# Dots of all feature pairs: two samples per matmul instead of one, in a fused embedding and perceptron kernel

### What is the reference?

```python
e = jnp.stack([tbl_0[ids[:, 0]], ..., tbl_25[ids[:, 25]]], axis=1)      # (2048, 26, 128)
combined = jnp.concatenate([dense[:, None, :], e], axis=1)              # (2048, 27, 128)
z = jnp.einsum('bfd,bgd->bfg', combined, combined)[:, iu, ju]           # 351 pairs, iu < ju
h = jnp.concatenate([z, dense], axis=1)
h = jnp.maximum(h @ W_top1 + b_top1, 0.0)                               # 512
h = jnp.maximum(h @ W_top2 + b_top2, 0.0)                               # 256
y = h @ W_top3                                                          # 1
```

### What was edited?

All pairs of tiles now do the dots as the last one did: two samples side by side are 54 columns, multiplied by themselves, in 32 matmuls a step in place of 64; the two blocks off the diagonal are not used. A step fills 432 columns of its bank in place of 216, and all of them are copied. `zs` keeps its size but holds one tile, where it held two: the first copy of a tile waits until the tile before it has been stored. The copies become items ("move") of the program list, one or two picks after the dots. In the last pair each copy comes right after its dots, as before.

```diff
+MOVES = [1, 2, 3, 4, 6, 7, 8, 9]
+SOON_MOVES = [1, 1, 2, 3, 5, 6, 7, 8]
...
         between[SOON_DOTS[k] if last else SLOTS[k]].append(("dots", u, k))
+    for k in range(STEPS):
+        between[SOON_MOVES[k] if last else MOVES[k]].append(("move", u, k))
...
-    return [("dots", v, k) for k in range(STEPS)] + [
+    return [(work, v, k) for k in range(STEPS) for work in ("dots", "move")] + [
...
         def z_of_sample(t, s):
+            first = S // TWO * COLS * (s // TWO) + NF * (s % TWO)
             if t < TILES - TPP:
-                return zs[COLS * s:COLS * s + NF, t % 2, 0:ROW, :]
-            first = S // TWO * COLS * (s // TWO) + NF * (s % TWO)
+                return zs[first:first + NF, s % TWO, 0:ROW, :]
             return zs_two[first:first + NF, t % TPP, s % TWO, 0:ROW, :]
...
-                for q in range(GQ if u == NP - 1 else 0):
+                for q in range(GQ):
                     for h in range(S // TWO):
                         first = (k * GQ + q) * S + h * TWO
                         two = xt[:, u % 2, first:first + TWO, :].rearrange("p s f -> p (s f)")
                         mm = nc.tensor.matmul(ps_g[S // TWO * COLS * h:S // TWO * COLS * h + TWO * NF, k % DG,
                                                    q * TWO * NF:(q + 1) * TWO * NF], two, two, start=True, stop=True)
-                for q in range(GQ if u < NP - 1 else 0):
-                    for s in range(S):
-                        one = xt[:, u % 2, (k * GQ + q) * S + s, :]
-                        mm = nc.tensor.matmul(ps_g[COLS * s:COLS * s + NF, k % DG, q * NF:(q + 1) * NF], one, one,
-                                              start=True, stop=True)
                 mm.then_inc(dots_ready, 1)
...
-                if g == 0 and t >= 2:
+                if g == 0 and t:
-                    act.wait_ge(z_stored[t % 2], (t // 2) * 16 * S)
+                    act.wait_ge(z_stored[(t - 1) % 2], ((t - 1) // 2 + 1) * 16 * S)
-                nc.scalar.copy(zs[:, t % 2, :, g * GQ:(g + 1) * GQ],
-                               ps_g[:, k % DG, 0:GQ * NF].rearrange("p (q g) -> p g q", q=GQ)).then_inc(dots_moved[0], 1)
+                nc.scalar.copy(zs[:, :, :, g * GQ:(g + 1) * GQ].rearrange("p i g q -> p (i g) q"),
+                               ps_g[:, k % DG, 0:GQ * TWO * NF].rearrange("p (q r) -> p r q", q=GQ)).then_inc(dots_moved[0], 1)
```

More of the change, by code:

```diff
@@ L214, in dlrm_tower @@
         dn = sb("dn", [P, DN, CW])
-        zs = sb("zs", [P, 2, NF, Q])
+        zs = sb("zs", [P, TWO, NF, Q])
         zs_two = xt[:, (NP - 2) % 2].rearrange("p b f -> p (b f)")[:, 0:TPP * TWO * NF * Q]\
@@ L625, in _ @@
             load_dense(1)
-            serve = {"table": round_table, "dense": move_dense, "pick": move_pick, "turn": move_turn, "dots": move_dots,
+            serve = {"table": round_table, "dense": move_dense, "pick": move_pick, "turn": move_turn, "move": move_dots,
                      "load_dense": load_dense, "w1": move_w1, "mlp1": move_mlp1, "mlp2": move_mlp2, "mlp3": move_mlp3}
             for work in program:
-                if work[0] in serve and not (work[0] == "dots" and work[2] % 2):
+                if work[0] in serve and not (work[0] == "move" and work[2] % 2):
                     serve[work[0]](*work[1:])
-                if work == ("dots", NP - 1, STEPS - 1):
+                if work == ("move", NP - 1, STEPS - 1):
                     store_last_z()
@@ L672, in move_dots @@
                     return
[L673 to L677, removed]
+                if g == 1 and t:
+                    dve.wait_ge(z_stored[(t - 1) % 2], ((t - 1) // 2 + 1) * 16 * S)
+                nc.vector.tensor_copy(zs[:, :, :, g * GQ:(g + 1) * GQ].rearrange("p i g q -> p (i g) q"),
+                                      ps_g[:, k % DG, 0:GQ * TWO * NF].rearrange("p (q r) -> p r q", q=GQ))\
                     .then_inc(dots_moved[1], 1)
@@ L729, in _ @@
             make_onehot(0, 0)
-            serve = {"table": split_table, "pick": next_onehot, "dots": move_dots, "w1": split_w1, "split": split_zt,
+            serve = {"table": split_table, "pick": next_onehot, "move": move_dots, "w1": split_w1, "split": split_zt,
                      "weigh": weigh_h2}
             for work in program:
-                if work[0] in serve and not (work[0] == "dots" and work[2] % 2 == 0):
+                if work[0] in serve and not (work[0] == "move" and work[2] % 2 == 0):
                     serve[work[0]](*work[1:])
```

### What did one profiled run look like?

The page is one execution under the profiler, slowest core; times in us unless marked ns, Lnnn a source line. Parts: engine busy times, 40 slices in busy tenths (PEclk is TensorE's granted clock), DMA queues, the critical chain, the costliest instruction groups (busy, mean ns, idle before and its releaser), DMA issues.

```text
span 367.9 us, 13642 instructions
## 1 busy us (share of the span) xinstructions
PE 330.6 (90%) x5904; PEld 301.0 (82%) x5904; DVE 251.4 (68%) x737; ACT 144.0 (39%) x261; POOL 248.6 (68%) x266
## 2 busy tenths in 40 slices
PE   0557679998999999999999999999999989899996
PEld 0546568986889998999899998999889988799984
DVE  2899999869979458855879467855777267731320
ACT  2445444354343334423434344423534434333232
POOL 3777777777777777777777777777777777770100
PEclk9999999999999999999999999999999999999999
DMA  8999733353636235532726245532663263423600
GB/s 229 284 277 266 209 122 98 121 154 90 169 82 163 77 104 126 156 84 76 178 78 160 76 141 114 138 80 83 167 173 70 74 176 92 98 64 68 89 20 3
DMA packets 67798, 46.24 MB, mean 126 GB/s; under 512 B 52159, under 2 KB 59343, under 8 KB 67738
## 3 DMA queue, kind: packets, MB, share of 16 engines
q1 hardware_dynamic: 54156, 16.05, 20.4%
q0 software_dynamic: 8272, 16.85, 16.4%
q10 hardware_dynamic: 5310, 12.45, 10.5%
HBM read 39.58 MB, written 5.76 MB: 123 GB/s over the span
## 4 chain that ended last, share of the span: by engine, by line
PE 80%; DVE 12%; issue 3%; ACT 3%; DMA 2%; ACTq 0%; DVEq 0%
PE ps_t L424 38%; PE ps_m L484 12%; PE ps_g L463 12%; DVE onehot L653 8%; PE ps_m L497 8%; PE ps_t L438 6%; DVE table_lo L661 3%; DMA ids_b<-in_ids_rows 2%; PE ps_g L458 2%; ACT xt L554 1%; PE ps_m L505 1%; DVE w_lo L661 1%; ACT xt L565 0%; ACT w_hi L596 0%; ACT table_hi L538 0%
## 5 line engine op out<-in xcount | busy, mean ns | idle before, releaser
L399 POOL DMA_INDIRECT x<-in_tbl,idx x256 | 246.6, 963 | 82.2 <-issue 75.6
L653 DVE TENSOR_SCALAR onehot<-ids_b,row_id 125x256 fp32r<-125x256 int32 x608 | 192.3, 386 | 51.1 <-PE ps_t L424 45.3
L424 PE MATMUL ps_t<-onehot,table_lo 125*128 125x256 f32 x608 | 156.9, 296 | 27.0 <-DVE table_lo L661 12.5
L424 PE MATMUL ps_t<-onehot,table_hi 125*128 125x256 f32 x608 | 148.0, 281 | 0.5 <-issue 0.5
L424 PEld LDWEIGHTS ps_t<-onehot,table_lo 125*128 125x128 f32 x608 | 115.1, 189 | 36.9 <-issue 18.2
L424 PEld LDWEIGHTS ps_t<-onehot,table_hi 125*128 125x128 f32 x608 | 115.4, 190 | 0.2
L554 ACT COPY xt<-ps_t 128x256 f32<-128x256 f32 x80 | 54.3, 679 | 133.5 <-PE ps_t L424 130.5
L463 PEld LDWEIGHTS ps_g<-xt 128*27 128x27 f32 x3584 | 40.7, 104 | 16.7 <-issue 14.6
L463 PE MATMUL ps_g<-xt 128*27 128x27 f32 x3584 | 50.6, 192 | 3.6 <-issue 2.1
L565 ACT COPY xt<-ps_t 128x512 f32<-128x512 f32 (+1 forms) x68 | 48.1, 708 | 0.7 <-issue 0.7
L438 PE MATMUL ps_t<-ident,x 128*128 128x128 f32 x256 | 39.3, 273 | 0.0
(11 more groups left out here) (48 smaller groups left out, 195.7 us busy)
## 6 DMA issues: line engine op xcount, KB each, us to landing
ids_b<-in_ids_rows ACTq DMA_DIRECT2D x16, 640.0 KB
arrived<-in_tbl SPq DMA_DIRECT2D x12, 448.0 KB
z_scratch<-zs SPq DMA_DIRECT2D x56, 87.8 KB
x<-in_tbl,idx POOLq DMA_INDIRECT x256
arrived<-z_scratch SPq DMA_DIRECT2D x32, 58.5 KB
dn<-in_dense_cols ACTq DMA_DIRECT2D x8, 128.0 KB, 2.1
arrived<-z_scratch SPq DMA_DIRECT2D x15, 52.0 KB
arrived<-in_w_pairs SPq DMA_DIRECT2D x1, 702.0 KB
```

What stands on the lines that cost most here:

```text
L399: pool.indirect_dma_start(x[:, n % XR, i, :], None, table, bass.IndirectOffsetOnAxis(ap=idx[:, v * TPP + tl, f:f + 1], axis=0))\
L424: mm = nc.tensor.matmul(ps_t[:, n % 2, 0:CW], tables[k][part][:, c * D:(c + 1) * D], onehot[0:VP, onehot_place(pn, c), :], start=(c == 0 a ...
L653: last = nc.vector.tensor_scalar(onehot[0:VP, onehot_place(pn, c), :], ids_k, row_id[0:VP, c:c + 1], None, ALU.is_equal)
```

### How long did it take before?

| | |
|---|---|
| time, median of 3 runs (lowest to highest) | 370.17 us (369.72 to 370.93) |
| the profiled execution: its time, and its span | 369.67 us, 367.9 us |
| TensorE matmuls busy, of the span | 330.6 us (90%) |
| TensorE matmuls busy from 170 to 210 us | 39.53 us of 40.00 |
| VectorE / ScalarE busy | 251.4 us (68%) / 144.0 us (39%) |
| chain that ended last: TensorE / VectorE / "issue" | 80% / 12% / 3% |
| VectorE copy of a step of dots, 216 / 432 columns | 382 / 607 ns (median) |
| ScalarE copy of a step of dots, 216 / 432 columns | 339 / 518 ns (median) |

### Did it help?

About level: a run takes 0.45% more time than it did.

| | before | with the change |
|---|---|---|
| time, median (lowest to highest) | 370.33 us (368.79 to 372.06), 19 runs | 372.21 us (370.41 to 377.01), 19 runs |
| ratio of the two, 95% interval | | 1.0045 (1.0026 to 1.0064) |
| span of the profiled execution | 367.9 us | 372.3 us |
| start of the last pair's dots, in it | 333.7 us | 336.2 us |
| from there to the first layer of the last pair | 20.1 us | 22.2 us |

The change makes the kernel slower by 0.45%, 1.7 us. The traces show more than the times: the spans differ by 4.4 us.

The account below looks back on a forecast made before the run. TensorE was taken to set the pace, busy 39.53 of 40 us from 170 to 210 us. Sum: 370.2 - 4 + 0.5 + 5 = 371.7, less about 0.7, gives 371.0 us; range 365.5 to 377.

Parts of the forecast that it names:

- slower as the likeliest side at 0.44: Whole kernel: chances given were slower 0.44, faster 0.38, within 0.3% 0.18.
- The dots get about 4 us cheaper: TensorE's 56 one-sample steps: two-sample form takes 0.83 us a step, not 0.90, saving 56 x 0.07, about 4 us.
- The store of the even tile moves about 2.7 us later, ScalarE stands still and TensorE waits: Even-to-odd tile turn: store moves from 233.3 to 236 us; TensorE waits about 0.8 us in six or seven phases.
- the 5 us forecast: Single room's total: TensorE waits for ScalarE 0 to 2 us, taken as 0.8, in each of six or seven phases.
- fewer instructions to fetch between the steps: Between the steps of dots: fewer instruction fetches take about 0.7 us off the sum.
- the dearer copies on VectorE in the first phase: First phase, where VectorE lacks slack: copies dearer by 0.23 us each, put at 0.5 us in all.

### Why was the prediction right on the whole, and where its steps failed?

The forecast was 371.0 us, with slower as the likeliest side at 0.44; measured are 372.2 us and 1.0045 times the time before.

**The main cause.** The change trades a gain in TensorE's dots for later copies and a single room, and the second is the larger. With the order and the single room alone and the old dots the kernel took 1.0118 times the time before (4.4 us more); the two-sample matmuls then gave back 3.1 us (1.0113 with the old matmuls in the changed kernel, 1.0029 with the new ones, on the same chip). The remainder is the 0.3 to 0.45% measured. Of the 1.0118 the order makes most, by the middle values: with the copies late, two rooms and the old dots the kernel took 1.0075 times the time before (1.0033 to 1.0116, 2.8 us), and its trace has 2.3 us more at the end. What the room adds to that is not clear of the noise. Giving the changed kernel two rooms again gave 1.0017, and putting one single copy back to its old place 1.0018. Both point to a smaller loss, but they were taken in another session than the 1.0029, and all these intervals overlap; what each of the two does is shown in the traces, not by the times.

**"The dots get about 4 us cheaper": the size holds, its derivation does not.** Timed, the form is worth 3.1 us. But the forecast took 0.83 us a step from the last pair, where steps follow one another. Between other work a two-sample step takes 0.94 us, 0.80 us from first to last matmul and 0.14 until the next item, against 0.67 us for an undisturbed one-sample step and 0.94 us on average (52.4 us over 56) for a real one. So the forecast gain of 0.07 us a step is not in the traces: against the changed kernel with the old matmuls they show 1.2 us less in all steps together, and 1.0 us of that is a shorter wait for a store. Where the 3.1 us come from stays open. In part the traces hide it, since the profiled execution of the change was the slowest of its twelve, 2.1 us above their median, and that with the old matmuls was near its own. The granted clock was 0.995 or less in 4 of 6 executions with the old matmuls in the changed kernel and in 1 of 12 of the change beside them. Over all kernels it was that low in 15 of 24 executions with late copies and the old matmuls, in 13 of 46 of the kernel before and in 13 of 55 with the new matmuls. So a lower clock may be part of it, but no run isolates that: in the kernel with the single room, the old dots and short copies the three executions at a higher clock took as long (median 376.0 us) as the three at a lower one (376.2 us).

**"The store of the even tile moves about 2.7 us later, ScalarE stands still and TensorE waits": the mechanism is right, its share too wide.** At 163 us ScalarE waited 1.91 us for the store, and the first layer took 6.69 us in place of 5.71. The forecast charged 0.8 us to each of six or seven phases. The trace has it in one of them, and another wait of 1.4 us in the first phase, where no first layer gives slack. With two rooms both waits are gone and the stretch to the last dots is 3.4 us shorter, in place of the 5 us forecast. These two waits are 2.4 us of it. The rest goes with a wait of 1.6 us for a gather at 321 us, which with two rooms is 0.8 us for something else; the gathers had themselves waited 1.7 us for TensorE at 259 us. Timed, two rooms were worth 0.4 to 1.0 us.

**What the forecast missed: the end.** It looked at the new order only where a copy waits. It did not follow SyncE to the end, where a copy one pick later delays the store of the last tile before the last pair (tile 13), that holds the store of tile 14 in SyncE's queue (6.4 us after the last dots begin, before 4.1), and the last pair's first layer starts 22.2 us after them and not 20.1 us. Every kernel with this late copy has 22.1 to 22.8 us there, also the one with the old dots and two rooms, and the kernel with that copy put back has 20.1 us. So 2.1 us were missing on the slower side; they stand against the 1.6 us by which the single room was overcharged. That the sum came out within 1.2 us of the measured time is in part luck: two terms were wrong in opposite ways, and the terms as the traces have them add up to the 4.4 us between the profiled executions, not to the 1.7 us timed.

**The small terms.** The forecast took off 0.7 us for fewer instructions to fetch between the steps. No row and no run gives that time; the pages of the profiles show only that the queue of instructions moved 0.54 MB in place of 0.77. It added 0.5 us for the dearer copies on VectorE in the first phase. No run isolates it; the long copies in place of the short ones, under old matmuls and one room, gave 1.0113 against 1.0118, no cost at all.

**What limits the gain.** With two rooms and the late end removed the terms would sum to less than before, but hardly by 3 us; no run did both. GpSimd issues 256 gathers 1.25 us apart, and the last turns need them. In the kernel before the last gather is issued at 329.4 us. In the execution with the one copy put back, whose last gathers were late, the last landed 2.74 us after its issue began, and the last dots followed 0.7 us behind. By these, the last dots of the kernel before, at 333.72 us, could start hardly 1 us earlier whatever TensorE saves ahead of them (an estimate: 329.4 + 2.7 + 0.7 = 332.8 us). The profile with two rooms has them at 332.83 us.

The Trainium skill, in "SBUF — State Buffer", section "SBUF: two separate sides", says that some copies of VectorE between places in SBUF keep GpSimd from writing the descriptors of its own transfers. The traces agree in two executions: gathers of 5.07 and 4.85 us, where 0.95 is usual, each began within 0.2 us of such a conversion of z (153.62 against 153.66 us, 151.44 against 151.25 us). Four more gathers that began within 0.2 us of such a conversion took 2.4 to 2.6 us, in the two kernels with the old matmuls and the single room. The conversion and the split behind it end 1.8 us after the conversion began; the gathers of 2.6 us end 0.8 us later, as if they had only been held back by them. Of the 5 us that explains half, and the rest stays open.

### What carries over to other kernels?

When a change moves small copies later to make a wait cheap, follow each of them through the queue that stores its result, to the end of the kernel: there the slack of the steady phases is missing, and in the traces one copy out of 64 was worth 2.1 us of the end. Price a form of short matmuls by first matmul to first matmul of the next item, in the place where it will stand, not by its row among its own kind, and test each part of a compound change by itself, since here a gain of 3 us and a loss of 4.4 us looked like one small effect. Before counting on a gain of the busiest engine, look for the stream beside it with almost no slack, here gathers at 1.25 us each. And see where a profiled execution stands among the timed ones before adding up its terms: here that of the change was 1.9 us above the median, as much as the whole effect.

### What did the runs show of the hardware that was not expected?

- 64 weight loads of 27 columns in a row do not run evenly: every 7 to 9 ns, with pauses, most of 0.2 to 0.4 us, in many steps (one step 0.67 us, another 1.45 us, for the same work). 32 loads of 54 columns ran without any, in 53 steps of 56 within 0.01 us of 0.94 us.
- A gather usually issued in 0.95 us took about 5 us in two of eight profiled executions, at the same place of the program, as VectorE began to convert z. In one of them TensorE then idled 3.87 us, and its clock was granted at 0.70 and 0.92 in the next two windows (6 and 20 us).
- Idle times of TensorE of 2.0 and 2.2 us in the first phase were followed by a granted clock of 0.66 over 5 us; idle times of 1.1 and 1.3 us at the same place were not.
